# Roots taken two tiles at a time and layer normalisations moved from GpSimd to ScalarE between two expert stages, with other step orders

## The chip, the cores and the metric

The kernel runs on one core of one Trainium2 chip. The metric is the device time of one execution in microseconds; the time before is 1159.03 us, the median of three runs (1158.87 to 1165.46). In the text PE is TensorE, ACT is ScalarE, DVE is VectorE, POOL is GpSimd and SP is SyncE.

## The reference, cut to what matters

`x` has 2 x 1024 tokens of 256 features. Four layers each add to it; each takes a layer normalisation or `x` itself.

```python
x = x + xattn0(ctx, layernorm(x), ...)      # layer 0: attention over the sequence
x = x + ffn0(layernorm(x), ...)             # layer 1: 8 experts, two chosen per token, and a shared one
x = x + xattn1(layernorm(x), ctx, ...)      # layer 2: 4 heads over 64 context rows
x = x + ffn1(layernorm(x), Wg, W1, b1, W2, b2)   # layer 3: each of 8 experts chooses its best 512 tokens
def layernorm(x):                           # eps = 1e-5
    return (x - mean(x)) / sqrt(var(x) + eps)
def ffn1(x):
    S = sigmoid(x @ Wg).T                   # [8, 2048]
    G, I = top_k(S, 512)
    ...
```

The stretch that the change touches lies between the experts of layer 1 and those of layer 3. There `x` gets layer 1's two weighted expert results per token, is normalised for layer 2, goes through layer 2's attention, is normalised again for layer 3, and layer 3's gate values are worked out for all tokens.

## The kernel before

The 2048 tokens are 16 tiles of 128 tokens (one per partition). The stretch is one software pipeline over the tiles. Every engine has a loop of its own, `for i in range(FIRST, LAST)`, with i from -6 to 25; in step i it issues, for tiles at fixed distances from i, the operations that are its own, in an order written out by hand. Engines wait for each other on semaphores alone, and each works its instructions strictly in order. For one tile the work is:

- POOL gathers the second expert result from memory (`gathered_high`, L658, an indirect DMA), DVE adds it weighted (`combine_high`, L1669) and measures the tile (`sums2`, L1676, and `mean_variance`, L1692).
- POOL works out one over the root of the variance (`inverse_tile`: L690, then a power, L693) and the shift (L706), and ACT normalises the tile (`normalized2`, L1080).
- Layer 2: PE transposes (L2291), ACT and DVE split it in a high and a low part (L763, L1705), PE makes the scores (six products, L1924), DVE takes maxima (L1709), ACT exponentials (L1095, four heads), DVE reciprocals and shares (L1713, L1717), PE transposes (L2304), ACT and DVE split (L763, L1722), PE makes the result (six products), DVE adds it to `x` (`added1`, L1726).
- DVE measures the new tile (`sums3`, `mean_variance`), POOL takes the root again and normalises itself (`normalized3`, L712), PE transposes (L2318), ACT and DVE split it (L763, L1732). For every four tiles PE makes the logits of eight gates over 512 columns (`logits1`), ACT copies them out, PE turns them (L2334), and ACT and DVE make the gate values (L1120, L1758, L1763). PE spreads the gate values over the partitions (L2340).

The eight PSUM banks are used in turn, in PE's order (`banks_in_turn`); PE waits before a bank until its former use has been read.

Ahead of the loop, DVE adds the first expert result of all 16 tiles (`combine_low`, L1662). The rows for it are gathered by POOL once all experts but the last have stored their results. DVE first waits for every block of every expert to be stored (`blocks_done`), and then for those gathers. POOL waits for every block too, before it gathers the second results.

Behind the loop, when all gate values are spread, DVE searches for the 512th largest gate value of every expert in eight rounds (`reached`, L1803, then small integer operations, L1811 and L1813 among them). Meanwhile weights of layer 3's first expert, loaded by SP once `x` of the last tile is final, are split by ACT (`v_h`) and POOL (`v_l`, L732). Then tokens are listed and gathered and the experts run.

## Time and profile before

| what | value |
|---|---|
| median of three runs | 1159.03 us |
| the profiled execution's own time | 1161.87 us |
| its span | 1160.3 us |
| PE busy | 976.4 us (84%) |
| DVE busy | 741.1 us (64%) |
| ACT busy | 551.3 us (48%) |
| POOL busy | 425.6 us (37%) |
| mean granted TensorE clock | 0.926 |

All times inside the span count from its start. A busy engine has an instruction in work; successive instructions of one engine overlap a little, so starts are closer together than durations say. The granted clock is a share of 2.4 GHz; 0.50 is the lower level, 1.2 GHz. The whole-span shares hide the stretch in question: it lies between the last matmul of layer 1, which starts at 792.75 us, and the search, which starts at 889.67 us.

### The profile page before, as it was taken

How to read it: one execution, taken by the hardware profiler on the slowest of the kernel's cores; microseconds unless marked ns; L12 is line 12 of the kernel's file. 1: busy time of each engine (PE TensorE's matmuls, PEld its weight loads, DVE VectorE, ACT ScalarE, POOL GpSimd, SP SyncE). 2: the span in 40 equal slices, each digit the busy share in tenths (PEclk: the TensorE clock that was granted, in tenths of full speed). 3: DMA queues.
4: the chain of work that ended last, by engine and by line, in shares of the span. 5: the costliest groups of instructions: out<-in, count | busy, mean ns of one | idle time of the engine just before them, and what ended most of it. 6: DMA issues, size and time to landing. Idle time of an engine off the chain costs nothing.

```text
span 1160.3 us, 19491 instructions
## 1 busy us (share of the span) xinstructions
PE 976.4 (84%) x6712; PEld 899.6 (78%) x6713; DVE 741.1 (64%) x1695; ACT 551.3 (48%) x1250; POOL 425.6 (37%) x403
## 2 busy tenths in 40 slices
PE   2769999779999599999999999993774159999993
PEld 2659998668999379999999999993662148898893
DVE  5579888378888566644434444335776748877770
ACT  2548777448778344324443444432663034434530
POOL 3540001350111400763303333336886035554632
PEclk9879999879999799999999999997797569999997
DMA  9700000010000120231323333122116114455421
GB/s 332 261 1 1 2 1 2 1 50 1 1 1 1 47 97 8 102 120 39 124 97 113 118 113 113 41 73 77 33 50 221 73 38 116 119 133 164 114 33 18
DMA packets 44823, 88.33 MB, mean 76 GB/s; under 512 B 7122, under 2 KB 37906, under 8 KB 42450
## 3 DMA queue, kind: packets, MB, share of 16 engines
q0 software_dynamic: 10896, 36.84, 11.3%
q1 hardware_dynamic: 27666, 43.38, 10.9%
q10 hardware_dynamic: 6192, 7.21, 1.8%
q8 instruction: 41, 0.67, 0.2%
q14 instruction: 28, 0.23, 0.1%
HBM read 56.68 MB, written 30.21 MB: 75 GB/s over the span
## 4 chain that ended last, share of the span: by engine, by line
PE 71%; DVE 12%; POOL 7%; ACT 4%; issue 3%; DMA 2%; ACTq 0%; DVEq 0%; SPq 0%; POOLq 0%
PE psum L1924 40%; PE psum L2199 9%; PE psum L2433 7%; PE psum L2037 4%; PE psum L2185 3%; POOL xn L712 2%; DVE reached L1803 2%; POOL rms L557 2%; PE psum L2018 1%; DVE hot L1854 1%; POOL rstd L693 1%; PE psum L2055 1%; DMA xb<-expert_rows 1%; DVE dup L1233 1%; PE psum L2161 1%
## 5 line engine op out<-in xcount | busy, mean ns | idle before, releaser
L1574 DVE TENSOR_TENSOR hT_l<-psum,hT_h 128x384 fp32r<-128x384 f32 x108 | 53.0, 491 | 122.5 <-ACT hT_h L763 121.7
L589 POOL TENSOR_TENSOR oT_l<-oT,oT_h 128x256 fp32r<-128x256 f32 x32 | 23.3, 729 | 241.9 <-ACT oT_h L763 241.9
L1924 PE MATMUL psum<-w_h,xbT_h 128*128 128x320 f32 (+1 forms) x304 | 102.1, 336 | 1.0 <-issue 0.9
L1924 PE MATMUL psum<-w_h,xbT_l 128*128 128x320 f32 (+1 forms) x304 | 98.6, 324 | 0.0
L1924 PE MATMUL psum<-w_l,xbT_h 128*128 128x320 f32 (+1 forms) x304 | 98.0, 322 | 0.0
L2199 PE MATMUL psum<-w_h,hT_h 128*128 128x256 f32 x324 | 94.2, 291 | 1.6 <-DVE hT_l L1574 1.6
L2199 PE MATMUL psum<-w_l,hT_h 128*128 128x256 f32 x324 | 91.1, 281 | 0.0
L754 POOL DMA_INDIRECT y<-ye,tokens x32 | 57.6, 1800 | 86.9 <-DVE ye L1913 79.6
L1362 DVE TENSOR_TENSOR pT_l<-psum,pT_h 128x512 fp32r<-128x512 f32 x128 | 84.4, 680 | 6.9 <-ACT pT_h L763 6.7
L625 POOL TENSOR_TENSOR w_l<-w_raw,w_h 128x4352 fp32r<-128x4352 f32 x8 | 77.1, 9643 | 24.7 <-ACT w_h L763 24.6
L763 ACT ACTIVATE pT_h<-psum 128x512 fp32r<-128x512 f32 x128 | 69.7, 602 | 27.6 <-PE psum L2037 27.5
L1924 PE MATMUL psum<-kT,qT 128*128 128x512 f32 x256 | 78.1, 430 | 2.6 <-ACT prob L874 2.5
L763 ACT ACTIVATE hT_h<-psum 128x384 fp32r<-128x384 f32 x108 | 47.2, 487 | 69.2 <-PE psum L2185 68.5
L1354 DVE TENSOR_REDUCE neg_main<-psum 128x1 f32<-128x1024 f32 x64 | 77.7, 1214 | 3.1 <-PE psum L1924 3.1
L983 ACT ACTIVATE silu<-psum 128x384 f32<-128x384 f32 x108 | 49.5, 466 | 61.7 <-PE psum L1924 61.5
L874 ACT ACTIVATE prob<-psum,neg_max 128x1024 f32<-128x1024 f32 x64 | 71.5, 1117 | 10.6 <-DVE neg_max L1355 10.4
L2199 PE MATMUL psum<-w_h,hT_l 128*128 128x256 f32 x270 | 75.8, 281 | 0.0
L2433 PE MATMUL psum<-v_h,g_h 128*128 128x256 f32 x256 | 74.9, 292 | 0.0
L2433 PE MATMUL psum<-v_h,g_l 128*128 128x256 f32 x256 | 72.3, 283 | 0.0
L2433 PE MATMUL psum<-v_l,g_h 128*128 128x256 f32 x256 | 72.3, 282 | 0.0
L738 POOL DMA_INDIRECT gathered<-token_rows,tokens x32 | 46.8, 1463 | 60.3 <-issue 42.2
L2037 PE MATMUL psum<-ident,prob 128*128 128x128 f32 x512 | 67.6, 273 | 1.1 <-DVE pT_l L1362 0.8
(405 smaller groups left out, 3195.1 us busy)
## 6 DMA issues: line engine op xcount, KB each, us to landing
w_raw<-in_experts POOLq DMA_DIRECT2D x8, 2176.0 KB, 9.0
v_raw<-in_experts SPq DMA_DIRECT2D x8, 2048.0 KB, 7.9
expert_rows<-zeros SPq DMA_DIRECT2D x1, 6144.0 KB, 21.9
expert_results<-zeros SPq DMA_DIRECT2D x1, 6144.0 KB, 39.8
xb<-expert_rows SPq DMA_DIRECT2D x39, 128.0 KB, 2.0
expert_results<-y_sb ACTq DMA_DIRECT2D x38, 128.0 KB, 1.7
x<-in_x SPq DMA_DIRECT2D x4, 512.0 KB, 7.7
token_rows<-xn SPq DMA_DIRECT2D x4, 512.0 KB, 3.0
```

The source lines that it names most:

```text
L625: pool.tensor_tensor(w_l[side][:], w_raw[:], w_h[side][:].bitcast(F32), ALU.subtract).then_inc(s["ws_l"], 1)
L754: pool.indirect_dma_start(out=out, out_offset=bass.IndirectOffsetOnAxis(ap=tokens[:, e, t:t + 1], axis=0), in_=ye1[:, t, :], in_offset=Non ...
L763: act.activation(o, i, ACT.Copy).then_inc(s[name], n)
L874: act.activation(prob[:, u % 3, :].rearrange("p (c k) -> p c k", c=2), psum[:, z:z + 2, :], ACT.Exp, bias=neg_max[:, i:i + 1], accum_out=d ...
L983: act.activation(silu[:, lo:hi], psum[:, 2 * c, 0:hi - lo], ACT.Silu).then_inc(s["si_s"], 1)
L1354: small(dve.tensor_reduce(neg_main[:, i:i + 1], psum[:, z:z + 2, :], AX.XY, ALU.max, negate=True))
L1362: dve.tensor_tensor(pT_l[o], psum[:, 4 + bank, :].rearrange("p (k c) -> p k c", k=4), pT_h[o].bitcast(F32), ALU.subtract).then_inc(s[f"rin ...
L1574: dve.tensor_tensor(hT_l[:, 3 * c:3 * c + whole, :], psum[:, 5 + c, 0:whole * P].rearrange("p (k c) -> p k c", k=whole), hT_h[:, 3 * c:3 * ...
L1924: last = pe.matmul(o, l, r, start=n == 0, stop=n == len(pairs) - 1)
L2037: last = pe.transpose(psum[:, bank, k * P:(k + 1) * P], prob[:, u % 3, (4 * c + k) * P:(4 * c + k + 1) * P], ident[:])
L2199: last = pe.matmul(psum[:, 7, 0:D], a[:, k, :], w[:, down + k * D:down + (k + 1) * D], start=k == 0 and m == 0, stop=k == FT - 1 and m == 1)
L2433: last = pe.matmul(result_at(t), a[:, f, cols], w[:, w2], start=f == 0 and m == 0 and t % 2 == 0, stop=f == FT1 - 1 and m == 2 and t % 2 == 1)
```

## The change

- POOL takes the root for two tiles in one go: `inverse_pair(a)` works on layer 2's tile a and layer 3's tile a - 8 together. It works out one over the root and the shift (minus mean times root) of both, in four small instructions. For a below 8 there is only layer 2's tile, from 16 on only layer 3's.
- Both normalisations are activations on ACT (`normalized`), with scale and bias from those results; POOL's `normalized3` goes.
- DVE's wait for all blocks ahead of `combine_low` goes, so that only the gathers are waited for.
- The last group's logits are made in two pieces, three tiles and then one.
- The order of operations in a step is another one on PE, ACT, DVE and POOL, and with it the order of the PSUM banks. Layer 3's tiles are transposed and split a step later, i - 5 in place of i - 4.

```diff
+APART = 8
+        pair_mv = sb("pair_mv", [P, TILES + APART, 2, 2], F32, at1)
+        pair_rstd = sb("pair_rstd", [P, TILES + APART, 2], F32, at1)
+        pair_shift = sb("pair_shift", [P, TILES + APART, 2], F32, at1)
 # POOL
-            def inverse_tile(t):
-                r = rstd[:, t:t + 1]
-                pool.tensor_scalar(r, mean_var[:, t, 1:2], 1.0, LN_EPS, ALU.mult, ALU.add).then_inc(s["veps"], 1)
-                inverses[0] += 1
-                pool.wait_ge(s["veps"], inverses[0])
-                pool.tensor_tensor(r, r, neg_half[:, 0:1], ALU.pow).then_inc(s["rstd_s"], 1)
-                pool.wait_ge(s["rstd_s"], inverses[0])
+            def inverse_pair(a):
+                n = slice(0 if a < TILES else 1, 2 if a >= APART else 1)
+                r, sh = pair_rstd[:, a, n], pair_shift[:, a, n]
+                if a < TILES:
+                    pool.wait_ge(s["aggr_s"], 2 * TILES + a + 1)
+                if a >= APART:
+                    pool.wait_ge(s["aggr3_s"], a - APART + 1)
+                pool.tensor_scalar(r, pair_mv[:, a, n, 1], 1.0, LN_EPS, ALU.mult, ALU.add).then_inc(s["veps"], 1)
+                pool.tensor_scalar(sh, pair_mv[:, a, n, 0], -1.0, None, ALU.mult).then_inc(s["sh_s"], 1)
+                pool.wait_ge(s["veps"], 2 * GROUPS + a + 1)
+                pool.tensor_tensor(r, r, neg_half[:, n], ALU.pow).then_inc(s["rstd_s"], 1)
+                pool.wait_ge(s["rstd_s"], 2 * GROUPS + a + 1)
+                pool.tensor_tensor(sh, sh, r, ALU.mult).then_inc(s["sh_s"], 1)
...
-                if 0 <= i - 5 < TILES:
-                    normalized3(i - 5)
+                if 0 <= i + 2 < TILES + APART:
+                    inverse_pair(i + 2)
                 if 0 <= i + 6 < TILES:
                     gathered_high(i + 6)
-                if 0 <= i + 3 < TILES:
-                    shifted2(i + 3)
 # ACT
+            def normalized(t, which, sem):
+                a = t + APART * which
+                act.wait_ge(s["sh_s"], 2 * SHIFTS1 + 2 * (a + 1))
+                act.activation(xn[:, t, :], x[:, t, :], ACT.Identity, bias=pair_shift[:, a, which:which + 1],
+                               scale=pair_rstd[:, a, which:which + 1]).then_inc(s[sem], 1)
...
+                if 0 <= i + 3 < TILES:
+                    normalized(i + 3, 0, "xa_s")
...
+                if 0 <= i - 4 < TILES:
+                    normalized(i - 4, 1, "xn_s")
 # DVE
-            blocks_done(dve)
             for t in range(TILES):
                 if t % GT == 0:
                     dve.wait_ge(s[f"got{t // GT}"], GT * 16)
                 combine_low(t)
 # PE
+                if i - 5 == TILES - 1:
+                    last_logits = bank("logits", GROUPS - 1)
+                    logits1(last_logits, TILES - GT, GT - 1)
...
+                if i - 6 == TILES - 1:
+                    logits1(last_logits, TILES - 1, 1).then_inc(s["lg_s"], 1)
```

The first place is POOL in a loaded step of the tile loop, before the change: one gather (L658), three small instructions for the layer-2 tile (L690, L693, L706), two small ones and the wide normalisation for the layer-3 tile (L712).

```order
L658 DMA y_got<-expert_results,slot 128x256
L690 TENSOR_SCALAR rstd<-mean_var 128x1
L693 TENSOR_TENSOR rstd<-rstd,neg_half 128x1
L706 TENSOR_SCALAR shift<-mean_var,rstd 128x1
L690 TENSOR_SCALAR rstd<-mean_var 128x1
L693 TENSOR_TENSOR rstd<-rstd,neg_half 128x1
L712 TENSOR_SCALAR xn<-x,mean_var,rstd 128x256
```

After the change POOL's same step is one gather and four small instructions of two columns each; `pair_mv`, `pair_rstd` and `pair_shift` hold layer 2's tile in column 0 and layer 3's in column 1.

```order
L669 DMA y_got<-expert_results,slot 128x256
L704 TENSOR_SCALAR pair_rstd<-pair_mv 128x2
L705 TENSOR_SCALAR pair_shift<-pair_mv 128x2
L707 TENSOR_TENSOR pair_rstd<-pair_rstd,neg_half 128x2
L709 TENSOR_TENSOR pair_shift<-pair_shift,pair_rstd 128x2
```

Both wide operations and one of the two powers have left POOL's step. The second place is ScalarE in the same loaded step, before: four exponentials, layer 2's normalisation (L1080), and three copies out of PSUM.

```order
L1095 ACTIVATE p,d<-psum,m 128x64 x4
L1080 ACTIVATE xn<-x,shift,rstd 128x256
L763 ACTIVATE p1T_h<-psum 128x256
L763 ACTIVATE x2T_h<-psum 128x2x128
L763 ACTIVATE x_h<-psum 128x256
L1095 ACTIVATE p,d<-psum,m 128x64 x4
```

And after, where L1081 stands for layer 2's normalisation and again for layer 3's:

```order
L1096 ACTIVATE p,d<-psum,m 128x64 x4
L1081 ACTIVATE xn<-x,pair_shift,pair_rstd 128x256
L763 ACTIVATE x2T_h<-psum 128x2x128
L763 ACTIVATE p1T_h<-psum 128x256
L763 ACTIVATE x_h<-psum 128x256
L1081 ACTIVATE xn<-x,pair_shift,pair_rstd 128x256
L1096 ACTIVATE p,d<-psum,m 128x64 x4
```

One wide activation more for each tile, and the copies stand in another order behind it. The third place is TensorE at the end of the loop, before: the last group's logits (`x2T_h`, `x2T_l` against the gate weights) in one piece of 512 columns, then the transposes of twelve spread tiles.

```order
L2318 MATMUL psum<-ident,xn 128x128 x4
L1924 MATMUL psum<-x2T_h,gate_h 8x512
L1924 MATMUL psum<-x2T_h,gate_l 8x512
L1924 MATMUL psum<-x2T_l,gate_h 8x512
L1924 MATMUL psum<-x2T_h,gate_h 8x512
L1924 MATMUL psum<-x2T_h,gate_l 8x512
L1924 MATMUL psum<-x2T_l,gate_h 8x512
L2340 MATMUL psum<-ident,spread 128x128 x12
```

And after, from the last three of six products over 384 columns (three tiles), then six over 128 columns (the last tile).

```order
L1927 MATMUL psum<-x2T_h,gate_h 8x384
L1927 MATMUL psum<-x2T_h,gate_l 8x384
L1927 MATMUL psum<-x2T_l,gate_h 8x384
L1927 MATMUL psum<-x2T_h,gate_h 8x128
L1927 MATMUL psum<-x2T_h,gate_l 8x128
L1927 MATMUL psum<-x2T_l,gate_h 8x128
L1927 MATMUL psum<-x2T_h,gate_h 8x128
L1927 MATMUL psum<-x2T_h,gate_l 8x128
L1927 MATMUL psum<-x2T_l,gate_h 8x128
L2343 MATMUL psum<-ident,spread 128x128 x12
```

The last tile's own products have become a quarter as wide; the others stand ahead of them.

## Rows read from the trace of the kernel before

**Rows 1.** Chain that ended last, 785 to 905 us: its shares by line

```profile
by line: POOL xn L712 16.6%; POOL rstd L693 12.7%; PE psum L1924 8.6%; issue 8.4%; DVE reached L1803 7.7%; DVE x L1662 6.6%; POOL y_got L658 5.6%; POOL rstd L690 4.8%; PE psum L2199 3.6%; POOL shift L706 3.2%; DVE base L1813 2.1%; PE psum L
```

**Rows 2.** Stretches: length, busy PE, PEld, DVE, ACT, POOL, granted clock, DMA share, GB/s

```profile
805.10:820.50 15.40, 9.84 (x38) 7.88 (x39) 9.46 (x31) 9.56 (x36) 12.14 (x23) 0.50 0.14 42
820.50:834.50 14.00, 10.76 (x72) 8.62 (x70) 13.06 (x49) 10.03 (x46) 11.00 (x19) 0.96 0.10 31
834.46:874.91 40.45, 29.94 (x195) 24.96 (x196) 31.24 (x110) 25.63 (x114) 34.73 (x61) 0.92 0.17 53
874.91:889.67 14.76, 9.04 (x44) 4.86 (x41) 5.36 (x23) 4.72 (x11) 6.70 (x10) 0.77 0.91 323
```

**Rows 3.** POOL in order of time, one loaded step (start us, us)

```profile
840.27 1.12 POOL L658 DMA_INDIRECT y_got<-expert_results,slot  x1 [0.18 <-issue]
841.47 0.18 POOL L690 TENSOR_SCALAR rstd<-mean_var 128x1 f32<-128x1 f32 x1
841.74 0.57 POOL L693 TENSOR_TENSOR rstd<-rstd,neg_half 128x1 f32<-128x1 f32 x1
842.40 0.27 POOL L706 TENSOR_SCALAR shift<-mean_var,rstd 128x1 f32<-128x1 f32 x1
842.76 0.18 POOL L690 TENSOR_SCALAR rstd<-mean_var 128x1 f32<-128x1 f32 x1
843.02 0.55 POOL L693 TENSOR_TENSOR rstd<-rstd,neg_half 128x1 f32<-128x1 f32 x1
843.68 1.22 POOL L712 TENSOR_SCALAR xn<-x,mean_var,rstd 128x256 f32<-128x256 f32 x1
845.07 1.12 POOL L658 DMA_INDIRECT y_got<-expert_results,slot  x1 [0.16 <-issue]
```

**Rows 4.** VectorE in order of time (start us, us, [idle before])

```profile
791.03 0.42 DVE L1574 TENSOR_TENSOR hT_l<-psum,hT_h 128x256 fp32r<-128x256 f32 x1
795.57 8.30 DVE L1662 SCALAR_TENSOR_TENSOR x<-y_low,weight,x 128x256 f32<-128x256 f32 x16 [4.12 <-DMA expert_results<-y_sb]
...
874.91 0.39 DVE L1726 TENSOR_TENSOR x<-psum,x 128x256 f32<-128x256 f32 x1
...
876.27 0.18 DVE L1692 BATCH_NORM_AGGREGATE mean_var<-stat 128x2 f32<-128x6 f32 x1
...
892.77 1.80 DVE L1811 TENSOR_TENSOR cand<-base_or,digit 128x1 int32<-128x1 int32 x1
894.61 2.26 DVE L1813 TENSOR_TENSOR base<-base,digit 128x1 int32<-128x1 int32 x1
...
899.88 0.16 DVE L1811 TENSOR_TENSOR cand<-base_or,digit 128x1 int32<-128x1 int32 x1
```

**Rows 5.** POOL in order of time, single instructions

```profile
791.18 1.00 POOL L658 DMA_INDIRECT y_low<-expert_results,slot  x1 [0.30 <-issue]
...
796.46 1.05 POOL L658 DMA_INDIRECT y_got<-expert_results,slot  x1 [2.21 <-issue]
...
879.58 1.22 POOL L712 TENSOR_SCALAR xn<-x,mean_var,rstd 128x256 f32<-128x256 f32 x1
...
889.90 9.25 POOL L732 TENSOR_TENSOR v_l<-v_raw,v_h 128x1024 fp32r<-128x1024 f32 x4 [7.64 <-ACT v_h L763]
```

**Rows 6.** DMA issues, 780 to 960 us: median us from issue to landing

```profile
y_got<-expert_results,slot POOLq DMA_INDIRECT x16, 2.9
```

**Rows 7.** ScalarE in order of time

```profile
823.30 0.62 ACT L1080 ACTIVATE xn<-x,shift,rstd 128x256 f32<-128x256 f32 x1
823.80 0.40 ACT L763 ACTIVATE p1T_h<-psum 128x256 fp32r<-128x256 f32 x1
```

**Rows 8.** Chain that ended last, single pieces (start us, us)

```profile
818.69 2.94 PE psum L1924 x12
...
880.86 0.70 PE psum L2318 x2
...
882.55 2.73 PE psum L1924 x6
```

More of the change, by code:

```diff
@@ L116, in banks_in_turn @@
     for i in range(FIRST, LAST):
-        order += [(name, i + ahead) for name, ahead in (("weights", 0), ("result", -1), ("scores", 2), ("gate", -4), ("tokens", 3))
+        order += [(name, i + ahead) for name, ahead in (("gate", -5), ("scores", 2), ("weights", 0), ("tokens", 3))
                   if 0 <= i + ahead < TILES]
-        order += [(name, (i + ahead) // GT) for name, ahead in (("columns", -6), ("logits", -5))
-                  if 0 <= i + ahead < TILES and (i + ahead) % GT == GT - 1]
+        if i - 5 == TILES - 1:
+            order.append(("logits", GROUPS - 1))
+        if i - 7 in GROUP_ENDS:
+            order.append(("columns", (i - 7) // GT))
+        if 0 <= i - 1 < TILES:
+            order.append(("result", i - 1))
+        if i - 6 in GROUP_ENDS[:-1]:
+            order.append(("logits", (i - 6) // GT))
     uses, held = {}, {}
```

108 lines of the change are left out of this document (47 added, 61 removed).

## The prediction

> **What bounds the kernel now.** I first read the chain that ended last, for the stretch between the two expert stages [rows 1]. What the reader is to see: four of its lines are POOL's (xn 16.6%, the power 12.7%, y_got 5.6%, the small L690 4.8%), with the shift 3.2%, while no single line of DVE or ACT inside the tile loop is near them. POOL is only 37% busy over the whole span, but here it is what the others wait for.
>
> Then the busy times by stretch [rows 2]. The four rows are the ramp (805.10 to 820.50 us), the filling of the pipeline, eleven steps from the `added1` of tile 4 (834.46) to that of tile 15 (874.91), and the tail up to the search (889.67). In the eleven steps, 40.45 us, POOL is busy 34.73 us and has small gaps between dependent instructions besides; DVE is busy 31.24, PE 29.94, ACT 25.63. In the row above them, before POOL has layer 3's tiles as well, DVE is the full one: 13.06 of 14.00 us.
>
> Then POOL's own order [rows 3]. One loaded step runs from one gather to the next, 840.27 to 845.07: 4.80 us with no wait for another engine, of which 1.22 is the wide normalisation and two dependent pairs of a small operation and a power take most of the rest.
>
> Ahead of the loop DVE is free at 791.45 and starts on the first results at 795.57, when the last store of layer 1 has landed [rows 4]. That work takes 8.30 us for 16 tiles, until 803.87, and the loop's first tile stands behind it.
>
> **The change part by part.**
>
> *DVE's wait for all blocks goes.* The gathers it really needs are issued before: the last of them at 791.18 [rows 5], landing some 2.9 us later if it is like those of the second results [rows 6], at 794.1. DVE reaches the last four tiles only after 12 x 0.52 = 6.2 us of its work, at 797.7, so nothing is left to wait for. It starts at 791.45 and ends at 799.75, 4.1 us sooner than 803.87. What is late next is the gather of tile 0's second result: POOL still waits for all blocks, issues it at 796.46 [rows 5] and it lands at 799.4. So the gain is at most 803.87 - 799.4 = 4.5; at the other end 2.5, if the ramp's first steps hang on something else. I take 4.1, because both numbers are of the same trace. **-4.1 us.**
>
> *One more small instruction for each tile on POOL in the ramp.* The layer-2 tile had three instructions and now has four. From rows 3 a small one has a pitch of 0.27 to 0.36 us. In the ramp POOL is busy 12.14 of 15.40 us, and TensorE, at its lower level (granted 0.50), is no less a limit [rows 2]. Six tiles of 0.3 would be 1.8 if POOL alone set the pace, 0 if TensorE does. I take **+0.5 us**, nearer to the second.
>
> *The loaded steps.* POOL's step becomes one gather and four small instructions. By the pitches of rows 3: 1.20 for the gather, 0.27 and 0.27 for the two first, 0.66 for the power, 0.36 for the product, 0.16 between: 2.9 us against 4.80. No row shows a power on two columns; it may cost what one column costs (0.57) or twice that, and POOL's step is then 2.9 to 3.5. POOL stops being the bound at either end.
>
> What is late next? DVE's work in the eleven steps stays as it is, 31.24 us: every instruction of it is issued in the new order too. ACT gets eleven normalisations. The row nearest is its own L1080, of the same form (both scale and bias are columns): start to start with the next instruction 0.50 us [rows 7], so 25.63 + 11 x 0.50 = 31.1 us. PE keeps its 29.94, shorter where the clock is granted in full. So DVE and ACT come out equally full, at 31.2 and 31.1, where POOL needed 40.45 with its gaps. Two engines that hand each tile back and forth will not both be at 100%. The nearest row for how full DVE can be in this pipeline is the second of rows 2, 13.06 of 14.00, or 93%. 31.24 / 0.933 = 33.5 us. The ends are 31.2 (no gap at all) and about 39 (a gap of 0.7 us in each step, see the rivals). **40.45 - 33.5 = -7.0 us.**
>
> Does the new order allow it? ACT's new `normalized(i - 4)` stands last in its step, but for work that comes once in four, and waits for POOL's pair i + 4. That pair waits for DVE's `mean_variance` of layer 2, which stands first in DVE's step. From there POOL needs about 1.6 us and ACT has 1.2 us of exponentials, 0.5 of the other normalisation and three copies in front, so the cover is there but is not wide: 0.5 to 1 us. If it is gone, the exponentials of the next tile stand behind the waiting activation, and DVE waits for those. The wait is spent in each step; that is the second rival below. The gather, behind the pair in POOL's order now, has two steps of DVE before it is used, with 1.1 + 2.9 us needed; it is covered. SP's stores of the normalised rows wait for ACT in place of POOL and nobody waits for them until the search is over.
>
> *The tail.* From the start of tile 15's `added1` (874.91) to the end of its normalisation (879.58 + 1.22 = 880.80) it is 5.9 us, because POOL is still working off the tiles before it, one after another. Now: to the end of the measurement 876.45 - 874.91 = 1.5 [rows 4], POOL's four small ones 1.6 with 0.1 of hand-over, ACT 0.62 with as much: 3.9. **-2.0 us.** The ends are -1.5, if POOL is just busy with the pair before, and -2.4, if nothing stands between DVE's two measuring operations.
>
> The last logits: 2.73 us for six products over 512 columns, at the lower TensorE level [rows 8]. A quarter of it, 0.7, is left for the last tile; the other 2.05 starts behind the last transposes, which end at 880.86 + 0.70 = 881.56, and runs beside the split of the last tile, which takes until 882.55: 1.0 us. At this level 2.05 - 1.0 = 1.05 us stick out, so the gain is 2.05 - 1.05 = 1.0; at the full level everything halves and it is 2.0 or more. I take the row's level with a little of the other: **-1.3 us.** The twelve spread transposes stand between these and the last columns as before, and hide the copy as before; the rest of the tail, the gate values and the spread, is the same list of instructions.
>
> Other step orders and the bank order move nothing else that I can price; they are in the 93%.
>
> **Sum.** -4.1 + 0.5 - 7.0 - 2.0 - 1.3 = -13.9 us. The profiled execution took 1161.87 us (span 1160.3), so it would take 1148.0. It is 2.84 us above the median of the runs, 1159.03, and that difference I leave as it is: **1145.1 us**. About 1% (11.6 us) is what a measurement of this kernel can tell from no change, so faster means under 1147.4, slower over 1170.6.
>
> Behind the search, do the 13.9 us last? The search is a chain of DVE and PE that starts when the spread is done. The weights of the first expert are split by POOL beside it, 889.90 to 899.15 [rows 5]; the first expert needs them only when the whole search is over and its tokens are found and gathered, so a later or earlier split costs nothing itself.
>
> **The rivals.**
>
> *TensorE falls to its lower level in the loaded steps.* In the eleven steps the granted clock was 0.92 on average, in the ramp 0.50 [rows 2]. For it: a slower TensorE step would be 2.94 us for twelve products [rows 8], three pairs of transposes at some 0.45 and 0.68 for a quarter of the logits, 5.0 in all, more than DVE's. Against it: what preceded the lower level in the trace was waiting, and there will be less. Price: about 1.4 us in some 6 full steps, +8: 1153. The trace would show a clock near 0.5 after the ramp.
>
> *Hand-overs leave a gap in each step.* ACT and DVE are equally full, and one exposed trip (ACT normalises, PE transposes, ACT copies) of 0.5 us in each of eleven steps costs 5.5: 1150.6. For it: that trip lies inside one step in the new order too, with two copies of ACT's beside it. Against: those two copies are about as long as the trip, and in the row with POOL less loaded DVE had 7% of gaps in all, which the forecast holds already.
>
> *The search meets the weights' split at a worse moment.* In the search DVE's two small operations took 1.80 and 2.26 us in the first round and 0.16 later [rows 4]. POOL's split, 9.25 us in four pieces of 2.31, started at 889.90; its second and third piece end at 894.53 and 896.84, DVE's two operations at 894.57 and 896.87. So DVE was held 1.64 + 2.10 = 3.7 us. The new tail shifts ACT's and POOL's start against the search by little, but one piece more could hold DVE: +2.3, to 1147.4; or none, -3.7. The Trainium skill (SBUF — State Buffer, section "SBUF: two separate sides") states that a GpSimd operation that reads SBUF and a VectorE operation with two SBUF inputs take one port pair in turn, each for its whole length. By that rule the pieces' ends are the ends of the held operations, and the trace agrees within 0.04 us.
>
> *Slower than before: ACT and DVE in series.* If the pair's double wait closes a circle inside one step (ACT's layer-3 normalisation waits for POOL, POOL for DVE's first operation, DVE for what ACT issues behind that normalisation), the parts of ACT and DVE no longer overlap: 31.1 + 31.2 = 62.3 us for the eleven steps, +28.8, 1174. It decides from 40.45 + 6.9 = 47.3 us for the eleven steps, the point where the loop eats what start and tail give. Against it: DVE's first operation needs only work of the step before, so the circle is two steps long.
>
> **How the numbers follow.** Forecast 0.78, with a range of its own of 1140 to 1150 (the ends of the terms, and the search's part); TensorE's level 0.05 (1153), gaps 0.10 (1150.6), the search 0.04 (1147.4), series 0.03 (1174). The range is 1140 to 1151.5: it leaves out series, most of TensorE's level, and a little below. Faster by over 1%: nine tenths of the forecast and half of the search, 0.72. Within 1%: 0.08 + 0.05 + 0.10 + 0.02, so 0.25. Slower: 0.03.
>
> **What would show it.** DVE's first results should start before 792 us and end at 800. The chain in the loop should be DVE, ACT and PE, with POOL's lines nearly gone; DVE's eleven steps should take 33 to 34 us with both DVE and ACT over 90% busy. From tile 15's `added1` to the search it should be about 11.5 us against 14.76. I am wrong if POOL is still on the chain in the loop, if ACT waits for POOL's shift in each step, or if the clock after the ramp is near 0.5; and if the stretch shrinks but the total doesn't, the search or the experts behind it took it back.

## The result

| | before | after |
|---|---|---|
| median of the runs | 1160.72 us (4 runs, 1158.87 to 1165.46) | 1146.53 us (4 runs, 1145.13 to 1148.44) |
| the profiled execution's own time | 1161.87 us | 1145.7 us |
| its span | 1160.3 us | 1144.1 us |

The change makes the kernel faster: the ratio of the times is 0.9873, 95% interval 0.9836 to 0.9909, or 14.7 us of 1161 (the two medians lie 14.2 us apart). The forecast was 1145.1 us.

To see where the time went, every later trace is cut at the same events. Zero is the start of layer 1's last products (790.75 us before, 788.24 after). Then come the start of DVE's first-result additions ("low"), POOL's first root, `added1` of tile 4 and of tile 15, and the search. "Stretch" is from zero to the search and "rest" from the search to the end; what lies ahead of zero is the same code in every kernel and varied by 5.8 us between the profiled executions (787.77 to 793.52 us), so a span alone is a poor measure of a part.

| us | low starts | first root | tile 4 | 4 to 15 | tail | stretch | rest |
|---|---|---|---|---|---|---|---|
| before | 4.82 | 14.42 | 43.71 | 40.45 | 14.76 | 98.92 | 270.63 |
| after | 0.62 | 11.17 | 41.57 | 31.86 | 11.94 | 85.37 | 270.49 |
| difference | -4.2 | -3.25 | -2.1 | -8.6 | -2.8 | -13.55 | -0.1 |

Of the span's 16.2 us, 2.5 lie ahead of zero and are not the change's; the forecast is held against the 13.55 of the stretch. Each row is one profiled execution. How far such rows scatter can be told from kernels that have the same instructions up to the event (the changed kernel, e6, e10 and e13 below): first root 10.90 to 11.45, tile 4 41.00 to 41.85, the eleven steps 31.81 to 31.88.

The chain that ended last, 785 to 892 us, after; it answers to [rows 1]:

```profile
by line: issue 12.5%; PE psum L1927 12.0%; DVE reached L1806 10.7%; ACT p L1096 10.7%; POOL y_got L669 5.6%; ACT xn L1081 5.5%; ACT x_h L763 3.1%; PE psum L2202 3.1%; PE psum L2343 2.8%; ACT x2T_h L763 2.6%; PE psum L2294 2.6%; ACT p1T_h L7
```

POOL had the two largest lines; among the largest only its gather is left. Its small instructions stand on the chain up to 826.15 us and nothing of POOL's stands on it from there to the search, so not in the eleven steps. ScalarE's exponentials, which had no line of their own among the first, stand at 10.7%, and its normalisations at 5.5%. The stretches by busy time, in the same columns as [rows 2]:

```profile
799.30:815.70 16.40, 9.34 (x36) 7.33 (x36) 8.89 (x28) 9.53 (x35) 12.35 (x29) 0.50 0.14 40
815.70:829.80 14.10, 11.70 (x76) 10.54 (x75) 13.54 (x49) 11.46 (x49) 10.64 (x22) 0.86 0.16 48
829.81:861.67 31.86, 27.26 (x192) 21.66 (x192) 29.91 (x108) 30.71 (x125) 18.46 (x52) 1.00 0.18 58
861.67:873.61 11.94, 8.42 (x49) 5.75 (x48) 5.80 (x23) 6.07 (x14) 3.57 (x10) 0.86 0.93 326
```

In the eleven steps (third row) ACT is busy 96% of the time and DVE 94%, POOL 58% in place of 86%, and TensorE's clock is granted in full, where it was 0.92. POOL's step, against [rows 3] (start us, us):

```profile
843.34 0.33 POOL L704 TENSOR_SCALAR pair_rstd<-pair_mv 128x2 f32<-128x2 f32 x1 [1.51 <-DVE pair_mv L1696]
843.76 0.22 POOL L705 TENSOR_SCALAR pair_shift<-pair_mv 128x2 f32<-128x2 f32 x1
843.93 0.71 POOL L707 TENSOR_TENSOR pair_rstd<-pair_rstd,neg_half 128x2 f32<-128x2 f32 x1
844.72 0.19 POOL L709 TENSOR_TENSOR pair_shift<-pair_shift,pair_rstd 128x2 f32<-128x2 f32 x1
```

A power on two columns takes 0.71 us against 0.57 on one, nearly the price of one for two tiles, and POOL now waits 1.51 us for DVE. The other side of the bargain is ScalarE's new normalisation, against [rows 7]: 0.49 us from its start to that of the next instruction, as there.

```profile
840.58 0.60 ACT L1081 ACTIVATE xn<-x,pair_shift,pair_rstd 128x256 f32<-128x256 f32 x1
841.07 0.39 ACT L763 ACTIVATE x2T_h<-psum 128x256 fp32r<-128x256 f32 x1
```

The start, on DVE against [rows 4] and on POOL against [rows 5]:

```profile
788.86 8.29 DVE L1665 SCALAR_TENSOR_TENSOR x<-y_low,weight,x 128x256 f32<-128x256 f32 x16
797.19 0.48 DVE L1672 SCALAR_TENSOR_TENSOR x<-y_got,weight,x 128x256 f32<-128x256 f32 x1
```

```profile
798.33 1.00 POOL L669 DMA_INDIRECT y_got<-expert_results,slot  x1 [0.30 <-issue]
799.41 0.18 POOL L704 TENSOR_SCALAR pair_rstd<-pair_mv 128x1 f32<-128x1 f32 x1
...
801.51 1.15 POOL L669 DMA_INDIRECT y_got<-expert_results,slot  x1 [0.56 <-issue]
...
804.60 1.11 POOL L669 DMA_INDIRECT y_got<-expert_results,slot  x1 [0.55 <-issue]
```

DVE starts without a wait and is through at 8.91 us from zero, where it was 13.12. But tile 0 is measured at 798.35, and POOL is in its fourth gather until 799.33: the first root comes 1.1 us later than DVE would allow. After it POOL needs 3.1 us a tile (801.51 to 804.60), where a gather and three small instructions took 2.8.

### The profile page after: what moved, and what is told of

Read it like the earlier page. It is cut to its first block, busy times and chain, and to the rows that moved or that the text cites. A ratio compares the mean times of both kernels' runs of the same rounds, so it can differ in the third digit from the quotient of the medians.

```text
span 1144.1 us, 19522 instructions
## 1 busy us (share of the span) xinstructions
PE 967.5 (85%) x6718; PEld 892.9 (78%) x6719; DVE 741.4 (65%) x1695; ACT 559.5 (49%) x1266; POOL 406.1 (35%) x403
## 4 chain that ended last, share of the span: by engine, by line
PE 71%; DVE 12%; ACT 6%; POOL 4%; issue 4%; DMA 2%; ACTq 0%; DVEq 0%; POOLq 0%; SPq 0%
PE psum L1927 40%; PE psum L2202 9%; PE psum L2442 7%; PE psum L2040 4%; PE psum L2188 3%; POOL rms L568 2%; DVE reached L1806 2%; PE psum L2021 1%; DVE dup L1236 1%; DVE hot L1857 1%; PE psum L2058 1%; DMA xb<-expert_rows 1%; ACT p L1096 1%; PE psum L2164 1%; DVE g_l L1892 1%
```

## The experiments

Twelve kernels. The ratio is to the kernel before on the same chip; the changed kernel's own is 0.9873 [0.9836, 0.9909]. The traces of all of them, cut as above (us):

| run | low starts | first root | tile 4 | 4 to 15 | tail | stretch | rest | ratio [95%] |
|---|---|---|---|---|---|---|---|---|
| e1_start_alone | 0.63 | 11.43 | 40.15 | 40.41 | 14.46 | 95.02 | 270.69 | 0.9963 [0.9945, 0.998] |
| e2_wait_back | 4.82 | 14.42 | 44.40 | 31.87 | 10.33 | 86.60 | 270.39 | 0.9913 [0.9885, 0.9941] |
| e3_wide_on_pool | 0.62 | 10.90 | 41.91 | 36.22 | 17.18 | 95.31 | 270.96 | 0.9974 [0.9957, 0.999] |
| e5_unpaired | 0.62 | 10.90 | 43.35 | 39.64 | 11.95 | 94.94 | 270.62 | 0.9948 [0.9933, 0.9963] |
| e6_logits_whole | 0.63 | 10.90 | 41.34 | 31.81 | 13.03 | 86.18 | 270.98 | 0.9892 [0.9863, 0.9921] |
| e7_old_orders | 0.63 | 10.91 | 41.31 | 31.95 | 12.50 | 85.76 | 270.62 | 0.9903 [0.987, 0.9935] |
| e8_pair_first | 0.63 | 10.22 | 40.80 | 32.11 | 11.91 | 84.82 | 270.68 | 0.988 [0.9853, 0.9908] |
| e9_three | 0.63 | 11.44 | 41.59 | 31.57 | 11.92 | 85.08 | 270.76 | 0.9888 [0.9861, 0.9916] |
| e10_split_later | 0.63 | 10.91 | 41.00 | 31.81 | 10.33 | 83.14 | 272.09 | 0.9885 [0.9859, 0.991] |
| e12_pair_later | 0.63 | 10.21 | 40.57 | 33.19 | 10.31 | 84.07 | 271.91 | 0.9887 [0.9864, 0.9911] |
| e11_all | 0.63 | 10.22 | 40.34 | 31.68 | 11.90 | 83.92 | 272.26 | 0.9866 [0.9838, 0.9894] |
| e13_split_beside | 0.63 | 11.45 | 41.85 | 31.88 | 11.85 | 85.58 | 266.66 | 0.9851 [0.9831, 0.9871] |

### The start, alone and taken back

`e1_start_alone` is the kernel before with one edit, `e2_wait_back` the changed kernel with the opposite one:

```diff
 # e1, in the kernel before; e2 has the line with a + in the changed kernel
-            blocks_done(dve)
             for t in range(TILES):
```

> The kernel before, without DVE's wait for all blocks and with nothing else of the change. The stretch, from the start of layer 1's last products to the search, is 98.9 us before and 85.4 after. My theory: the wait is worth what the first part of the pipeline shows, so the first results end 4.2 us sooner, POOL's first root 3.2 us sooner (four gathers stand ahead of it), and as POOL is the bound of all that follows, nearly all of it stays: stretch 95.5 to 96, total 3 us less. Rival: in the old order POOL has slack in the ramp, and the gain is lost before the loaded steps: total within 1 us of before.

> The kernel after, with DVE's wait for all blocks put back. My theory: the parts add up, so it loses what the wait is worth, 2 to 3.3 us, and the stretch is 87.5 to 88.7 us against 85.4. Rival: with POOL light the ramp absorbs it and it costs under 1 us.

The start alone shortens the stretch by 3.9 us and nothing else in the kernel: 0.9963 is 4.3 us. With the wait put back, tile 4 comes 2.8 us later than in the changed kernel, but the stretch is only 1.2 us longer, because its tail is 1.6 us shorter. That is not the wait's doing. TensorE, behind the last tile's transposes, after:

```profile
866.29 0.44 PE L2321 MATMUL psum<-ident,xn 128*128 128x128 f32 x2 [0.96 <-ACT xn L1081]
...
868.52 2.58 PE L2343 MATMUL psum<-ident,spread 128*128 128x128 f32 x12
...
872.95 0.63 PE L2343 MATMUL psum<-ident,spread 128*128 128x128 f32 x4 [1.50 <-ACT spread L763]
```

and with the wait put back, with the row of its tail by busy time:

```profile
871.70 0.44 PE L2322 MATMUL psum<-ident,xn 128*128 128x128 f32 x2 [0.96 <-ACT xn L1081]
...
873.43 1.48 PE L2344 MATMUL psum<-ident,spread 128*128 128x128 f32 x12
...
876.75 0.63 PE L2344 MATMUL psum<-ident,spread 128*128 128x128 f32 x4 [1.50 <-ACT spread L763]
```

```profile
867.08:877.60 10.52, 6.81 (x49) 4.29 (x48) 5.99 (x24) 6.26 (x15) 3.57 (x10) 1.00 0.90 316
```

The same instructions with the same waits (0.96 and 1.50 us), but 6.66 us from the first row to the last in one and 5.05 in the other: the granted clock was 0.86 over the one tail and 1.00 over the other. All kernels of the table whose tail is the changed kernel's own fall on one of two values, 11.9 or 10.3 us. Less these 1.6 us, the part of the change without the start is worth 98.92 - 86.60 - 1.6 = 10.7 us of stretch, and 10.7 + 3.9 = 14.6 against 13.55 for both together: the parts add to within 1 us. What is missing is missing at tile 4, where the earlier start brings 3.56 us in the old kernel (43.71 to 40.15) and 2.83 in the new one.

### The loaded steps: which part of POOL's relief counts

`e3_wide_on_pool` leaves the pairs and gives layer 3's wide normalisation back to POOL; `e5_unpaired` leaves both normalisations on ScalarE and works out each tile's root by itself, in four instructions of one column.

```diff
 # e3
 pool.tensor_tensor(sh, sh, r, ALU.mult).then_inc(s["sh_s"], 1)
+if a >= APART:
+    t = a - APART
+    pool.tensor_scalar(xn[:, t, :], x[:, t, :], pair_mv[:, a, 1, 0:1], pair_rstd[:, a, 1:2],
+                       ALU.subtract, ALU.mult).then_inc(s["xn_s"], 1)
 # ACT
-                if 0 <= i - 4 < TILES:
-                    normalized(i - 4, 1, "xn_s")
 # e5: the four instructions of inverse_pair(a) once for each of the two tiles
+for which in range(2):
+    if not 0 <= a - APART * which < TILES:
+        continue
+    r, sh = pair_rstd[:, a, which:which + 1], pair_shift[:, a, which:which + 1]
```

> The kernel after, with layer 3's normalisation issued by POOL again, behind the pair of roots. ACT has eleven wide activations less in the loaded steps. My theory (POOL's load was the bound): POOL's step becomes 3.2 + 1.3 = 4.5 us while it gathers and 3.0 without, so five steps at 4.5 and the rest near what DVE needs, the eleven steps 31.9 + 5 x 1.3 = 38 us, total 6 us more than after. Rival (the step orders made the gain): ACT, the fullest engine after, is relieved, and the eleven steps stay at 32 us or get shorter.

> The kernel after, with four small instructions for layer 2's tile and four more for layer 3's in place of four for both. My theory: POOL's loaded step is 3.2 + 1.5 = 4.7 us while it gathers, 3.1 without, so taking two tiles together is worth as much as moving the wide operation: the eleven steps 38 to 39 us, total 6 to 7 us more than after. Rival: small instructions of POOL are hidden, since ACT at 96% sets the pace, and it costs under 1.5 us.

Each edit gives back 9.9 and 9.6 us of the stretch, and leaves it at 95.31 and 94.94 us. That is where the start alone has it (e1, 95.02): over the whole stretch nothing of the rest of the change is left. But the two come to the same number by different ways. Against e1, e3 keeps 4.2 us of gain in the eleven steps (36.22 for 40.41) and loses 1.8 up to tile 4 and 2.7 in the tail. e5 keeps 0.8 us in the steps and 2.5 in the tail and loses 3.2 up to tile 4. That the sums are equal is chance. Nor is e5 exactly half of the old load: it has eight small instructions for a pair of tiles where the kernel before had five and the wide one.

What the two share is POOL's pace while it still gathers. In e3 POOL's lines hold 66% of the chain of the eleven steps, and it is busy 31.89 of 36.22 us. In e5 it is busy only 24.63 of 39.64 us, under both DVE and ACT, and yet, as long as it gathers, one step of it follows the other without a wait for another engine, 4.41 us here where the changed kernel's tiles come every 3.23 us:

```profile
836.34 1.12 POOL L669 DMA_INDIRECT y_got<-expert_results,slot  x1 [0.54 <-issue]
...
840.75 1.11 POOL L669 DMA_INDIRECT y_got<-expert_results,slot  x1 [0.39 <-issue]
```

So it is in the steps with a gather that POOL has to fall under DVE and ACT; the average over the eleven steps doesn't show it.

In e3 the loss lies only half in the eleven steps (+4.4) and half in the tail (+5.2, not expected). POOL works off the last tiles at its own pace there, since the last eight of layer 3 have no partner to share a root with:

```profile
866.54 1.24 POOL L712 TENSOR_SCALAR xn<-x,pair_mv,pair_rstd 128x256 f32<-128x256 f32 x1
...
869.16 1.25 POOL L712 TENSOR_SCALAR xn<-x,pair_mv,pair_rstd 128x256 f32<-128x256 f32 x1
...
874.39 1.24 POOL L712 TENSOR_SCALAR xn<-x,pair_mv,pair_rstd 128x256 f32<-128x256 f32 x1
```

2.62 us a tile, and the last one is normalised 9.2 us after its `added1`, later than before the change (5.9).

In e5 ScalarE waits for POOL's shift five times, 5.0 us in all, and the gaps cost more than themselves. ScalarE, and the eleven steps in stretches (columns as in rows 2, the last is all eleven):

```profile
840.40 0.60 ACT L1083 ACTIVATE xn<-x,pair_shift,pair_rstd 128x256 f32<-128x256 f32 x1 [1.38 <-POOL pair_shift L711]
...
844.65 0.60 ACT L1083 ACTIVATE xn<-x,pair_shift,pair_rstd 128x256 f32<-128x256 f32 x1 [0.82 <-POOL pair_shift L711]
```

```profile
839.30:843.30 4.00, 1.95 (x14) 1.72 (x14) 2.77 (x11) 2.81 (x12) 3.24 (x8) 0.91 0.34 111
843.30:847.30 4.00, 3.38 (x17) 3.09 (x17) 2.61 (x9) 2.93 (x12) 2.79 (x11) 0.50 0.18 53
...
831.29:870.93 39.64, 32.40 (x192) 27.34 (x192) 31.09 (x107) 31.83 (x125) 24.63 (x76) 0.81 0.14 47
```

TensorE was busy 1.95 of 4 us in the first row, and in the next its clock is at the lower level, 1.2 GHz. Over the eleven steps it is granted 0.81, and its 192 matmuls take 32.4 us in place of 27.3. So POOL's added step and the lower clock that came with the waiting are both in the 7.8 us, and no run here separates them.

### The orders and the last logits

`e6_logits_whole` makes the last group's logits in one piece of 512 columns. `e7_old_orders` does the same and gives PE, DVE and ACT the step orders of the kernel before, with layer 3's tiles a step earlier (APART = 7); pairs and both ScalarE normalisations stay.

```diff
 # e6
-                    logits1(last_logits, TILES - GT, GT - 1)
-                    logits1(last_logits, TILES - 1, 1).then_inc(s["lg_s"], 1)
+                    logits1(last_logits, TILES - GT, GT).then_inc(s["lg_s"], 1)
 # e7, besides (one line of each engine's order stands for the others)
-APART = 8
+APART = 7
-        order += [(name, i + ahead) for name, ahead in (("gate", -5), ("scores", 2), ("weights", 0), ("tokens", 3))
+        order += [(name, i + ahead) for name, ahead in (("weights", 0), ("result", -1), ("scores", 2), ("gate", -4), ("tokens", 3))
-                if 0 <= i - 4 < TILES:
-                    normalized(i - 4, 1, "xn_s")
+                if 0 <= i - 3 < TILES:
+                    normalized(i - 3, 1, "xn_s")
```

> The kernel after, with the last group's logits in one piece of 512 columns behind the last tile. In the tail (from the last tile's sum to the search) the kernel after takes 11.9 us. There the six products of 384 columns begin behind the last transposes and six of 128 follow, both partly at the higher TensorE level. My theory: one piece of 512 starts about 0.9 us later, when the last tile is split, and takes 1.4 us at the higher level and 2.7 at the lower: the tail grows by 0.5 to 1.3 us. Rival: the wait ahead of it lets the clock stay low through the twelve transposes behind it, and it is over 2 us.

> The kernel after (paired roots, both normalisations on ScalarE, no wait ahead of the first results), but with the step orders of the kernel before on PE, ACT, DVE and in the PSUM banks, the pairs seven tiles apart in place of eight so that the old order has no circle, and the logits in one piece. My theory (POOL's load was the bound, the orders are a small part): the eleven steps take 33 to 35 us against 31.9 after and 40.45 before, total 2 to 4 us more than after. Rival (the orders carry the gain): ACT's new operation stalls the old order in each step, the eleven steps are 38 us or more, and total 7 us or more above after.

The split logits are worth 1.1 us of tail. The orders are worth nothing that shows: the eleven steps take 31.95 us with the old ones.

```profile
834.83:866.78 31.95, 27.13 (x189) 20.99 (x190) 29.85 (x110) 30.18 (x123) 17.45 (x47) 1.00 0.20 63
```

DVE and ACT are as full as with the new orders. For the eleven steps both expectations of e7 missed, the theory by 1 to 3 us and the rival by more, and e7's stretch is only 0.4 us above the changed kernel's where 2 to 4 us of total were expected.

That the orders are worth nothing holds for the sum, not for every part. Up to `added1` of tile 0 the old orders are sooner: 28.02 us from zero in e1 and 28.21 in e7, 29.05 to 29.89 in the four kernels with the new orders and equal instructions (29.62 in the changed kernel). The first product of that tile's result on TensorE, after and in e7:

```profile
816.20 0.56 PE L1927 MATMUL psum<-vo_h,p1T_h 128*128 128x256 f32 x1
```

```profile
818.14 0.58 PE L1921 MATMUL psum<-vo_h,p1T_h 128*128 128x256 f32 x1
```

From zero that is 27.96 against 24.62 us. In the new order TensorE works the scores of tile 3 and the transposes of tile 4 first, and the pipeline isn't yet full enough for that to cost nothing. e7 gives its lead back between tiles 2 and 3, where ScalarE, in this mixture of old orders and pairs, waits for the first pair that holds two tiles:

```profile
828.32 0.60 ACT L1075 ACTIVATE xn<-x,pair_shift,pair_rstd 128x256 f32<-128x256 f32 x1 [1.20 <-POOL pair_shift L703]
```

So its equal 41.31 at tile 4 hides two effects. e7's tail, 12.50 us, is also 0.5 shorter than e6's, which has the same whole logits.

### The ramp

`e8_pair_first` lets POOL take each pair one step earlier, ahead of one more gather. `e9_three` works out an unpartnered layer-2 tile in three instructions, as before the change.

```diff
 # e8
-                if 0 <= i + 2 < TILES + APART:
-                    inverse_pair(i + 2)
+                if 0 <= i + 3 < TILES + APART:
+                    inverse_pair(i + 3)
 # e9, for a < APART
+pool.tensor_scalar(sh, pair_mv[:, a, n, 0], r, -1.0, ALU.mult, ALU.mult).then_inc(s["sh_s"], 1)
```

> The kernel after, with POOL's roots one place earlier against the gathers (the first root stands behind three gathers, not four). In the kernel after, the ramp gave 2.1 us up to tile 4 where its earlier start was worth 4.2. My theory: 1 us of that is lost because POOL's fourth gather stands ahead of the first root, so the first root starts 1.0 to 1.5 us sooner and tile 4 is reached about 1 us sooner: total 1 us less than after. Rival: what is won in the root comes back as a later gather, or the lower TensorE level sets the ramp: no change within 0.5 us, or worse if the gather of a tile is late for DVE in the loaded steps.

> The kernel after, with three small instructions in place of four on POOL as long as there is only layer 2's tile (the first eight). In the kernel after POOL's step in the ramp is 3.08 us, before it was 2.82. My theory: POOL sets the ramp's pace, so six or seven tiles win 0.2 to 0.26 each, tile 4 is reached 1.0 to 1.5 us sooner. Rival: TensorE at its lower level sets the pace and the gain is under 0.4 us.

e8's first root comes 0.95 us sooner than in the changed kernel, at 10.22 and outside the 10.90 to 11.45 of equal code. Tile 4 comes 0.8 sooner and the stretch is 0.55 shorter: half of what was expected, and less than equal code scatters at tile 4, so that no gain is shown. In e9 POOL does get its 2.8 us step back:

```profile
804.94 1.10 POOL L669 DMA_INDIRECT y_got<-expert_results,slot  x1 [0.46 <-issue]
...
807.77 1.09 POOL L669 DMA_INDIRECT y_got<-expert_results,slot  x1 [0.44 <-issue]
```

and tile 4 comes no sooner (41.59 against 41.57). POOL's fourth small instruction is there to be seen, but it isn't what the ramp waits for.

### The stall in the search

The first search round still has the two long operations on DVE. After (in [rows 4] they are the rows at 892.77 and 894.61, and POOL's split the last of [rows 5]):

```profile
876.71 1.80 DVE L1814 TENSOR_TENSOR cand<-base_or,digit 128x1 int32<-128x1 int32 x1
878.54 2.26 DVE L1816 TENSOR_TENSOR base<-base,digit 128x1 int32<-128x1 int32 x1
```

```profile
873.84 9.24 POOL L732 TENSOR_TENSOR v_l<-v_raw,v_h 128x1024 fp32r<-128x1024 f32 x4 [8.20 <-ACT v_h L763]
```

`e10_split_later` moves the split behind the search; `e12_pair_later` adds e8's edit to that, and `e11_all` e9's as well.

```diff
+            pool.wait_ge(s["cnt"], ROUNDS)
             for c in range(CUTS):
                 cols = slice(c * CUT, (c + 1) * CUT)
                 pool.wait_ge(s["vs_hs"], c + 1)
```

> The changed kernel, but POOL starts splitting the low part of the first expert's weights (v_l) only when the eight search rounds are over. Theory (DVE's two small integer operations of the first round, 1.80 and 2.26 us, are held by POOL's pieces): they take 0.16 us each, the time from the search's start to the kernel's end goes from 270.5 to 266.8, and the whole from 1146.5 to about 1142.8. Rival 1 (the hold has another cause, such as the first run of that code): they stay near 1.8 and 2.3 us and the time stays. Rival 2 (the split, 9.2 us, is late for the first expert once it starts after the search): the hold goes, but the rest stays at 270.5 or grows, by up to 5 us. The stretch ahead of the search is as in the changed kernel, 85.4 us, in every case.

> The changed kernel with two edits: POOL's pair for tile i + 3 in place of i + 2, and the split of v_l after the search. Theory: the effects add, stretch 84.8 in place of 85.4 us, rest 266.8 in place of 270.5, whole time 4.3 us under the changed kernel: 1142.2. Rival (the split is late for the first expert): about 0.6 us under it at most, 1146.

> The same with the third edit too, three small POOL instructions in place of four for the tiles of layer 2 that have no partner. Theory (TensorE and the hand-overs set the ramp's pace once POOL has the pair a step earlier): nothing more, within 0.3 us of the run with two edits. Rival (POOL's four instructions still pace the ramp once the first root is earlier): up to 1 us sooner at tile 4, 41.4 - 1.8 = 39.8 us in place of 40.8.

The hold went from the first round and came back behind the search. (e10's stretch, 83.14 us where 85.4 was expected, is no gain of the edit: its tail is the one of 10.3 us, and its instructions up to the search are the changed kernel's.) DVE with the split later:

```profile
874.00 0.16 DVE L1815 TENSOR_TENSOR cand<-base_or,digit 128x1 int32<-128x1 int32 x1
874.20 0.16 DVE L1817 TENSOR_TENSOR base<-base,digit 128x1 int32<-128x1 int32 x1
...
897.45 2.22 DVE L1820 TENSOR_TENSOR base<-base,digit 128x1 int32<-128x1 int32 x1
899.70 2.40 DVE L1822 TENSOR_TENSOR base_rep<-base 128x128 int32<-128x128 int32 x1
...
905.35 1.34 DVE L1836 TENSOR_TENSOR chosen<-chosen,above 128x128 bf16<-128x128 bf16 x1
```

```profile
897.32 9.29 POOL L733 TENSOR_TENSOR v_l<-v_raw,v_h 128x1024 fp32r<-128x1024 f32 x4 [32.77 <-PE psum L2383]
```

Three operations with two inputs from SBUF, which take 0.16, 0.29 and 0.22 us in the changed kernel, are held 2.06 + 2.11 + 1.12 = 5.3 us. That pays for the 3.7 us won in the first round and 1.6 more: the rest goes from 270.5 to 272.1. The hold's cause is POOL's split, as the theory had it; that the time falls by 3.7 us was wrong, and rival 2 gave the total right for another reason. The split wasn't late for the first expert, it held its new neighbours. With the two further edits the rest is the same, 271.9 and 272.3; the eleven steps of e12 took 33.2 us at full clock, because a gather came late once:

```profile
843.91 0.49 DVE L1673 SCALAR_TENSOR_TENSOR x<-y_got,weight,x 128x256 f32<-128x256 f32 x1 [1.91 <-DMA y_got<-expert_results,slot]
```

POOL issued it at 838.23, and it landed 5.65 us later in place of 2.9, with SP's store of 512 KB of normalised rows (838.35 to 841.37) beside it. So the stretches of these runs don't say whether small effects add. e11's tile 4 is 0.2 us sooner than e12's, as the theory had it, but equal code scatters by more.

What holds, then, is a matter of which operation lies beside the split. `e13_split_beside` is the changed kernel with each piece started when a round's last small operation is done, so that it runs beside the next `reached`, which reads PSUM:

```diff
             for c in range(CUTS):
                 cols = slice(c * CUT, (c + 1) * CUT)
                 pool.wait_ge(s["vs_hs"], c + 1)
+                pool.wait_ge(s["r1"], R1_FLAGS - 42 + 5 * (c + 1))
```

> The changed kernel, but each of the four pieces of the split of v_l (2.31 us) starts when DVE's last small operation of a search round (base, rounds 1 to 4) is done, so that it lies beside the next `reached` (2.35 us, which reads PSUM). Theory (a piece of POOL's holds up only DVE operations with two inputs from SBUF; `reached` isn't one, and in the run with the split after the search the hold came back on the two such operations behind the search and on one more): cand and base take 0.16 us in every round, base_rep 0.29, `reached` stays at 2.35, and search to end goes from 270.5 to 266.8 us; the whole 3.7 us less than the changed kernel in the same state. Rival (a piece also slows `reached`, or it overhangs and holds the next small operation): at most 2 of the 3.7 us are won.

```profile
880.52 0.16 DVE L1815 TENSOR_TENSOR cand<-base_or,digit 128x1 int32<-128x1 int32 x1
880.72 0.16 DVE L1817 TENSOR_TENSOR base<-base,digit 128x1 int32<-128x1 int32 x1
880.79 2.35 DVE L1807 TENSOR_SCALAR_CACHE_REDUCE reached<-psum,cand 128x2048 bf16<-128x2048 f32 x1
```

```profile
881.03 2.34 POOL L733 TENSOR_TENSOR v_l<-v_raw,v_h 128x1024 fp32r<-128x1024 f32 x1 [11.47 <-DVE base L1817]
```

`reached` keeps its 2.35 us beside the piece, no small operation is held in any round, and the rest is 266.66 us, 3.8 less than in the changed kernel; in the eight other kernels that leave the split where it was it is 270.4 to 271.0. The median is 1143.23 us (4 runs, 1142.85 to 1145.65), the ratio 0.9851 [0.9831, 0.9871]. It has the lowest ratio of all kernels here; the intervals overlap with the changed kernel's, so the timing alone doesn't put it ahead, but the trace shows the 3.8 us at the place they were aimed at.

## Why the prediction came out as it did

The sum was -13.9 us and the stretch shrank by 13.55. The mechanism was right in its main part: POOL set the pace and, relieved, left the chain to DVE, ACT and TensorE. The terms were less so. The ramp gave 1.5 us less than forecast, the loaded steps 1.6 more and the tail 0.5 less; that the first two cancel is luck. Term by term:

**DVE's wait, and the ramp (forecast -4.1 and +0.5, measured -2.1).** Low starts 4.2 us sooner, as worked out, and with nothing else changed (e1) tile 4 comes 3.56 sooner. The half microsecond between is what "What is late next" had not looked at: it had the landing of the first gather, and not the three gathers queued between it and the root. POOL's fourth gather ends at 799.33, behind the measurement of tile 0 (798.35), so the root gains 3.25 us (2.99 in e1) and not 4.1. The other 1.4 us, from e1's 40.15 to 41.57, come with the rest of the change, where the forecast had 0.5 for POOL's fourth instruction and nothing for the orders. The fourth instruction isn't it (e9: 41.59). The difference is there already at `added1` of tile 0, 28.02 against 29.62, and there e7 has it back with the old orders (28.21). So the step that failed is that the orders "move nothing else that I can price": in the ramp they put the result of tile 0 behind work for tiles 3 and 4. The rows show this on TensorE; no run changes TensorE's order alone. TensorE's lower level (granted 0.86 between 815.70 and 829.80, while e1 has 1.00 over the corresponding stretch) isn't needed for it: the products of tile 0's result run at the lower level in all of these kernels, and e7 has 1.00 from there to tile 4 and is no sooner there.

**The loaded steps (forecast -7.0, measured -8.6).** POOL's step fell below DVE's and ACT's, and these two then fill 94% and 96% of the time, as the 93% taken from the filling stage had it. The size was off in the other factor: DVE's busy time in these steps is 29.91 us and not 31.24, and 29.91 / 0.94 = 31.8. That isn't because two of its 110 instructions moved to the tail: e7 has all 110 and 29.85 us. The lengths of these 110 add up to 38.9 us in the kernel before and 38.4 in e7. The rest of the difference is overlap: successive instructions overlap by a little, busy time counts that once, and there is 7.7 us of it in the kernel before and 8.5 in e7, since the waits in the kernel before had pulled them apart. So busy time read from a pipeline with gaps was 4 to 5% more than the full pipeline needs. The forecast had it that DVE's work "stays as it is"; that is why the eleven steps came in under the 33 to 34 us that it named as its sign. POOL's power on two columns, which no row showed, was priced between 0.57 and 1.14; it takes 0.71.

**The tail (forecast -2.0 and -1.3, measured -2.8).** The logits in two pieces are worth 1.1 (e6). The last normalisation was expected 3.9 us after `added1`, against 5.9 before; it ends at 866.24, 4.6 us after 861.67. POOL did its part (the shift is there at 864.18). ACT is in order, though. It is still at tile 14's normalisation (864.25) and the gate values (864.75) then, and has a copy in front that waits 0.45 us for PE's transposes of the tile before, so it starts on the tile at 865.65 only: the step that failed is the "0.1 of hand-over" between POOL and ACT. ACT in the changed kernel's tail:

```profile
865.37 0.38 ACT L763 ACTIVATE x2T_h<-psum 128x256 fp32r<-128x256 f32 x1 [0.45 <-PE psum L2321]
865.65 0.59 ACT L1081 ACTIVATE xn<-x,pair_shift,pair_rstd 128x256 f32<-128x256 f32 x1
```

And 1.6 us of this tail depend on TensorE's level, which the forecast took as given.

**Behind the search (forecast: given back by nothing).** 270.63 before and 270.49 after. The first round's stall stayed as it was, 1.80 and 2.26 us: the new tail moves POOL's split and the search together. The Trainium skill (SBUF — State Buffer, section "SBUF: two separate sides") states that such an operation of GpSimd and a VectorE operation with two SBUF inputs exclude each other for their whole length; e10 and e13 show it on this kernel, the hold following the split to its new place, and gone where only a PSUM reader stands beside it.

**The rivals.** TensorE's lower level in the loaded steps didn't come: 1.00 over all eleven. It comes as soon as POOL makes the others wait (e5, 0.81), so it was a rival of a less relieved POOL. Hand-over gaps beyond the 7%, and the series of ACT and DVE, are absent. The late gather of e12 was on no list: the prediction called the gather covered, and 1.1 + 2.9 us were, but not 5.65. The search's share stayed, neither -3.7 nor +2.3; e13 shows that the -3.7 was there to be had.

**What stays open:** which engine's order costs how much at tile 0 and in the tail, why TensorE stays at its lower level longer in the changed kernel's ramp, and what part of e5's 7.8 us is the clock's.

## What to carry to other kernels

When one engine is the pace-maker of a pipeline, find the next two in line from the busy times of the loaded steps before anything is moved, and take off until it is below both. Do this for the steps with its full work and not for an average: in e5 POOL's busy time was below both over the eleven steps, but not while it gathered. With either part of the relief taken back (e3, e5) the whole stretch was no shorter than with the earlier start alone, though e3 kept half of the gain in the loaded steps. After the edit, look at what an in-order engine has in front of a moved operation at the pipeline's start and end, where the averages of the loaded part say nothing: an order that costs nothing in the full pipeline (31.86 against 31.95 us) can cost a microsecond while it fills. And a large two-input operation on GpSimd belongs beside VectorE work that reads PSUM, not beside its chain of small two-input ones; one wait on an existing semaphore puts it there.

## What the runs showed of the hardware

- The tail's same instructions with the same waits took 11.9 or 10.3 us, by TensorE's granted clock alone (0.86 or 1.00); twelve transposes took 2.58 or 1.48 us. Which of the two a kernel gets isn't told by its own tail, and 1.6 us is more than most single edits here are worth.
- For how long a GpSimd operation holds a VectorE operation with two SBUF inputs isn't told by the length that is shown for it. Beside a piece of the two-input split (2.31 us) the held operation ends with the piece, within 0.04 us. Beside GpSimd's one-input normalisation (1.24 us) the hold is short. In the kernel before, VectorE's `x<-y_got,weight,x`, which usually takes 0.45 us in these steps, started 0.19 us into one and took 0.63:

```profile
828.69 1.25 POOL L712 TENSOR_SCALAR xn<-x,mean_var,rstd 128x256 f32<-128x256 f32 x1
```

```profile
828.88 0.63 DVE L1669 SCALAR_TENSOR_TENSOR x<-y_got,weight,x 128x256 f32<-128x256 f32 x1
```

  In e3 it started 0.56 us into one and took its usual 0.45:

```profile
843.62 0.45 DVE L1674 SCALAR_TENSOR_TENSOR x<-y_got,weight,x 128x256 f32<-128x256 f32 x1
```

```profile
843.06 1.24 POOL L712 TENSOR_SCALAR xn<-x,pair_mv,pair_rstd 128x256 f32<-128x256 f32 x1
```

  `p<-p,d` (0.39 to 0.42 us elsewhere) behaves alike: 0.64 us in e3 when it starts 0.19 into the normalisation, and all operations held so end 0.82 or 0.83 us after the normalisation's start. When such an operation starts between 0.13 us ahead of the normalisation and 0.10 behind its start, it is the normalisation that takes 1.39 to 1.49 us. By the Trainium skill (SBUF — State Buffer, section "SBUF: two separate sides") the one that starts first keeps the other out for its whole length. The traces agree that such a pair excludes each other, in both directions; the 1.24 us shown are not the length of the hold, which the measured 0.45 us decides.
- On GpSimd a power on 128 x 2 elements takes 0.71 us and on 128 x 1 0.57: such an operation is nearly all fixed cost, and tiles are best taken together.
